# A two-layer graph network: three tiles of every two rounds fetched by single rows, index loads once per round

## The chip, the cores and the metric

The kernel runs on one core of a Trainium2 chip. The metric is the device time of one execution in microseconds (us); lower is better. The core has a matrix engine (TensorE, PE in the profile, its weight loads PEld), VectorE (DVE), ScalarE (ACT), GpSimd (POOL) and SyncE (SP), and 16 DMA engines that move data between its on-chip memory and HBM. Each engine runs its own instruction stream; semaphores tie the streams together. A name with a q behind it (SPq, ACTq, POOLq) is the engine's sequencer, which issues DMAs, loads registers and waits.

## What is computed

A graph has 12500 nodes with 256 features each (`x`) and 200000 edges (`src`, `dst`, sorted by `dst`). Cut to what matters:

```
def agg(h, eps):                      # segment_sum over the edges
    return (1 + eps) * h + segment_sum(h[src], dst, n)
h   = agg(x, eps1)                    # rows of 256 floats
h   = relu(relu(h @ W1a + b1a) @ W1b + b1b)
h   = agg(h, eps2)                    # rows of 512 floats
out = relu(h @ W2a + b2a) @ W2b + b2b
return layernorm(x + out)
```

All of it is float32. The kernel multiplies by W2a before the second aggregation (it is linear), so the first layer gathers rows of `x`, 1 KB each, and the second layer gathers rows of `hidden`, 2 KB each, which the first layer wrote.

## The kernel before

**Tiles, windows, rounds.** The edges are cut into tiles of 128. 14 tiles are a window (`TILES`), 4 windows a round (`WINS`), 28 rounds a layer (`ROUNDS`). For each tile the 128 source rows are brought on chip (`rows`), and PE multiplies them by a 128x128 one-hot matrix that DVE builds from the target indices (`onehot`), which adds them up by target node in `sum_ps`. A window's sum plus the node's own row becomes `z` (L954). After two windows (a half) the products follow: transposes (L648), the matrix products (L659, L684), with ScalarE copying and clamping between them (L764, L773, L767, L781). The last two tiles of a window (12 and 13) go another way: ScalarE and VectorE split them into a high and a low part (`split_high` L739, `split_low` L986).

**Who fetches the rows.** POOL gathers a tile with one indirect DMA (L506, in `gather_window`, L492) whose addresses come from `src_idx`. `rows` is a ring of 4 windows in the first layer and of 2 in the second, so POOL must wait until PE has summed the group of tiles that is overwritten (L501, L503). In each of the 26 middle rounds of a layer (kind `STEADY`) one tile, tile 11 of window 3 (`FETCH_J`, `FETCH_T`), is not gathered by POOL: its 128 rows come by 128 single DMAs of one row each into the buffer `fetched`. `fetch_rows` (L324) loads row addresses into registers and issues one DMA for each; SP issues 80 of them in four chunks of 20, ACT 48 in chunks of 8, 16, 8, 16. The addresses are computed by DVE at the start of the round (L1026), from `fetch_idx`, which SP loads a round ahead. PE waits for all 128 rows (L615) before that tile's matmul. In the first and the last round POOL gathers all tiles; the last window of a layer has only 9.

**Index loads.** SP loads `src_idx` and `dst_idx` by window: 14 and 15 columns, into one slot for each of the 4 windows (L341, L345). A slot may be overwritten once PE has summed the window of the round before, so SP waits for that sum ahead of each pair of loads (`round_loads`, L379 to L383).

**Order on the queues.** The order of each engine's stream is written out by hand. SP in a round (`round_steps`, L451): index loads of windows 2 and 3, chunk 0 of the rows, wait for all `z` of the round before, `own` loads, the store of window 0, (second layer: `resid` loads), chunk 1, the store of window 1, `fetch_idx`, index loads of windows 0 and 1 of the next round, chunk 2, store, chunk 3, store. ACT in a half (`half_steps`, L797): copies of the transposes, first clamps, `split_high` of one window, second clamps, a chunk of 8 rows, copies of the products, `split_high` of the other window, a chunk of 16 rows; in the second layer `normalize` stands in the place of the second clamps and copies. Both layers use loops of one round each (L476, L553, L711, L828, L1024), with the body written once.

Of the kernel before, what the change touches and what calls it, by code (L numbers as in the profile page):

```python
# [39 lines left out]
P = 128  # L40
# [28 lines left out]
SP_ROWS = sum(SP_CHUNKS)  # L69
EARLY = 4  # L70
# [19 lines left out]
def build(nc, x, src, dst, src_tiles, dst_tiles, w1a, b1a, w1b, b1b, w2a, b2a, w2b, b2b, eps1, eps2, out):  # L90
    ctx = ExitStack()
    with ctx:
# [17 lines left out]
        fetched = sb("fetched", [P, F_HID])  # L110
        fetch_idx = sb("fetch_idx", [1, P], I32)
        fetch_at = sb("fetch_at", [1, P], I32)
# [3 lines left out]
        dst_idx = sb("dst_idx", [P, WINS, 1 + TILES], I32)  # L116
# [76 lines left out]
        src_loaded = [sem(f"src_loaded{j}") for j in range(WINS)]  # L193
        dst_loaded = [sem(f"dst_loaded{j}") for j in range(WINS)]
# [3 lines left out]
        fetch_idx_in = sem("fetch_idx_in")  # L198
        fetch_at_ready = sem("fetch_at_ready")
        fetch_landed = [sem(f"fetch_landed{k}") for k in range(P // ROWS_SEM)]  # L200
# [90 lines left out]
        FIRST, STEADY, LAST = range(3)  # L291

        def gathered(kind, j, t):

            if kind == LAST and j == WINS - 1:
                return t < LAST_TILES
            return not (kind == STEADY and j == FETCH_J and t == FETCH_T)

        def gathers_in(layer, kind, slot, to=WINS):
            return sum(slot_of(layer, j, t) == slot and gathered(kind, j, t) for j in range(to) for t in range(TILES))  # L300

        def gathers_to(layer, r, kind, j, t):

            slot, r0 = slot_of(layer, j, t), layer * ROUNDS
            count = layer * (gathers_in(0, FIRST, slot) + (ROUNDS - 2) * gathers_in(0, STEADY, slot)
                             + gathers_in(0, LAST, slot)) + gathers_in(layer, kind, slot, j + 1)
            if kind != FIRST:
                count += gathers_in(layer, FIRST, slot) + (r - r0 - 1) * gathers_in(layer, STEADY, slot)
            return 16 * count

        def fetches_to(r, layer):
            return r - 2 * layer
# [11 lines left out]
        def fetch_rows(eng, kind, p0, n, layer):  # L324
# [3 lines left out]
            starts = load_regs(kind, fetch_at[0:1, p0:p0 + n], (N_NODES - 1) * row,  # L328
                               "each row's DMA checks its own address in the table")
            for p, at in enumerate(starts, start=p0):  # L330
                eng.dma_start(fetched[p:p + 1, 0:F_TAB[layer]].bitcast(U8),  # L331
                              flat[bass.ds(at, row)].rearrange("(o b) -> o b", o=1)
                              ).then_inc(fetch_landed[p // ROWS_SEM], 16)

# [3 lines left out]
        def _(sp):  # L338
            def load_src(w, j):

                sp.dma_start(src_idx[:, j, :], src_tiles[:, bass.ds(w * TILES, TILES)]).then_inc(src_loaded[j], 16)  # L341

            def load_dst(w, j):

                sp.dma_start(dst_idx[:, j, :], dst_tiles[:, bass.ds(w * TILES, 1 + TILES)]).then_inc(dst_loaded[j], 16)  # L345
# [3 lines left out]
            for j in range(EARLY):  # L349
                load_src(j, j)  # L350
# [4 lines left out]
            with nc.allow_non_contiguous_dma(reason="one node of each window"):  # L355
# [4 lines left out]
                         .rearrange("(w s) -> w s", s=SPACING)[:, 0:P]).then_inc(cuts_in, 16)  # L360
            general = load_flag(sp)
# [12 lines left out]

            def round_loads(r, layer, first_round, windows=range(WINS)):
                for j in windows:
                    if not (layer == 0 and first_round):

                        sp.wait_ge(groups_summed, groups_after((r - 1) * WINS + j))  # L379
                        sp.nop(nofuse=True)  # L380
                    if not (layer == 0 and first_round and j < EARLY):
                        load_src(r * WINS + j - layer * N_WIN, j)
                    load_dst(r * WINS + j - layer * N_WIN, j)  # L383
# [17 lines left out]
            def load_fetch_idx(r, layer):  # L401

                at = ((r * WINS + FETCH_J - layer * N_WIN) * TILES + FETCH_T) * P
                sp.dma_start(fetch_idx[:, :], src[bass.ds(at, P)].rearrange("(a b) -> a b", a=1)).then_inc(fetch_idx_in, 16)

            for layer in range(2):
                F = F_TAB[layer]
                r0 = layer * ROUNDS
                round_loads(r0, layer, True)
# [31 lines left out]
                own_load(r0, layer)  # L441
                if layer:
                    load_nodes(resid, F_OUT, x, r0 * WINS, (0, 1), layer, resid_loaded)

                load_fetch_idx(r0 + 1, layer)
                round_loads(r0 + 1, layer, False, (0, 1))

                def fetch_chunk(n):
                    fetch_rows(sp, mybir.EngineType.SP, sum(SP_CHUNKS[:n]), SP_CHUNKS[n], layer)

                def round_steps(r, next_fetch=False, last=False):  # L451
                    round_loads(r, layer, False, (2, 3))
                    if not last:
# [9 lines left out]
                    if not last:  # L463
                        fetch_chunk(1)
# [7 lines left out]
                    if not last:  # L472
                        fetch_chunk(3)
# [589 lines left out]
```

## Time and profile before

| | |
|---|---|
| median of 3 runs | 3933.92 us (3930.18 to 3940.58) |
| the profiled execution | 3924.95 us |
| its span in the trace | 3923.2 us |
| busy: PE, POOL | 90%, 75% of the span |
| busy: PEld, DVE, ACT | 54%, 32%, 21% |
| moved by DMA | 726.19 MB, mean 185 GB/s |

The span is the time between the first and the last recorded instruction; 1.75 us of the execution's own time lie around it. POOL "busy" is the time in which it works out the addresses of a gather; the time in which its sequencer issues one is not counted as busy.

### The profile page before, as it was taken

What the parts mean: (1) busy time and instruction counts of PE and PEld (TensorE: products, weight loads), DVE (VectorE), ACT (ScalarE), POOL (GpSimd) and SP (SyncE); (2) the same over time, 40 slices, a digit from 0 to 9 for tenths busy, and PEclk for the clock granted to TensorE, in tenths of its full rate; (3) what the DMA queues carried; (4) which work ended last, traced back from release to release, by engine and by line L of the source; (5) the groups of instructions that cost most, each with busy time, mean ns of one, the idle gap of its engine ahead of it and who ended that gap; (6) DMA issues with size and microseconds to landing.
All of it is one profiled execution on the core that took longest, in us unless ns stands there. A gap on an engine that the chain in (4) does not pass through costs nothing.

```text
span 3923.2 us, 60407 instructions
## 1 busy us (share of the span) xinstructions
PE 3539.7 (90%) x12080; PEld 2133.7 (54%) x12080; DVE 1253.8 (32%) x4742; ACT 825.9 (21%) x1676; POOL 2930.8 (75%) x3083
## 2 busy tenths in 40 slices
PE   5998999899999988999889999999999999999998
PEld 4776667666666666766634444444444444444444
DVE  3222222222222222222223334343333434334343
ACT  1221222222222221222212122122121212122121
POOL 7777777777777777777567777777777777777776
PEclk9999999999999999999999999999999999999999
DMA  5444444444444444444368787787878778787886
GB/s 154 135 129 133 129 131 128 128 132 128 134 128 131 128 126 134 128 134 127 106 206 253 237 254 238 242 248 236 253 238 252 237 239 250 237 253 238 247 242 203
DMA packets 359815, 726.19 MB, mean 185 GB/s; under 512 B 131686, under 2 KB 178698, under 8 KB 359780
## 3 DMA queue, kind: packets, MB, share of 16 engines
q0 software_dynamic: 196736, 604.57, 52.0%
q1 hardware_dynamic: 154322, 114.25, 9.5%
q10 hardware_dynamic: 8722, 7.00, 0.6%
q14 instruction: 25, 0.20, 0.0%
q8 instruction: 10, 0.16, 0.0%
HBM read 681.49 MB, written 44.04 MB: 185 GB/s over the span
## 4 chain that ended last, share of the span: by engine, by line
POOL 65%; issue 21%; PE 9%; DMA 2%; POOLq 1%; ACTq 1%; DVE 0%; ACT 0%; SPq 0%; DVEq 0%
POOL rows L506 65%; PE a_ps L659 3%; PE sum_ps L618 3%; PE b_ps L684 2%; DMA rows<-hidden,src_idx 1%; DMA rows<-in_x,src_idx 1%; POOLq L503 1%; DMA before_cut<-in_dst 0%; PE sum_ps L631 0%; POOLq L504 0%; PE t_ps L648 0%; ACTq L331 0%; ACT zT L764 0%; ACTq L733 0%; POOLq L553 0%
## 5 line engine op out<-in xcount | busy, mean ns | idle before, releaser
L618 PE MATMUL sum_ps<-rows,onehot 128*128 128x256 f32 (+1 forms) x5260 | 1910.2, 500 | 192.8 <-DMA rows<-hidden,src_idx 95.1
L506 POOL DMA_INDIRECT rows<-hidden,src_idx x1537 | 1463.7, 952 | 500.9 <-issue 497.6
L506 POOL DMA_INDIRECT rows<-in_x,src_idx x1537 | 1465.7, 954 | 470.5 <-issue 463.0
L618 PEld LDWEIGHTS sum_ps<-rows,onehot 128*128 128x128 f32 x5260 | 940.5, 190 | 1043.4 <-DMA rows<-hidden,src_idx 520.2
L906 DVE TENSOR_SCALAR onehot<-iota,dst_rel 128x128 fp32r<-128x128 f32 x3375 | 697.2, 299 | 8.0
L954 DVE SCALAR_TENSOR_TENSOR z<-own,own_scale,sum_ps 128x256 f32<-128x256 f32 (+1 forms) x224 | 137.5, 614 | 1506.6 <-PE sum_ps L631 1493.0
L659 PE MATMUL a_ps<-aT,w1b_s 128*128 128x256 f32 x1792 | 396.0, 379 | 0.6 <-ACT aT L773 0.6
L684 PE MATMUL b_ps<-w2a_s,hT 128*128 128x512 f32 x896 | 393.8, 592 | 0.6 <-ACT hT L773 0.6
L659 PEld LDWEIGHTS a_ps<-aT,w1b_s 128*128 128x128 f32 x1792 | 340.4, 190 | 47.2 <-ACT aT L773 1.0
L684 PEld LDWEIGHTS b_ps<-w2a_s,hT 128*128 128x128 f32 x896 | 170.2, 190 | 191.3 <-issue 187.5
L659 PE MATMUL a_ps<-zT,w1a_s 128*128 128x256 f32 x896 | 228.8, 413 | 38.5 <-ACT zT L764 38.5
L995 DVE TENSOR_TENSOR low<-rows,a_ps 128x512 fp32r<-128x512 f32 x222 | 149.9, 686 | 272.8 <-ACT a_ps L756 272.8
L767 ACT ACTIVATE hT<-t_ps,b2a_s 128x256 f32<-128x256 f32 x224 | 94.2, 471 | 666.4 <-PE t_ps L648 666.4
L753 ACT ACTIVATE high<-rows 128x512 fp32r<-128x512 f32 x333 | 206.5, 620 | 80.2 <-DMA rows<-hidden,src_idx 80.2
L684 PE MATMUL b_ps<-w2b_s,hT 128*128 128x256 f32 x896 | 223.3, 392 | 0.0
L659 PEld LDWEIGHTS a_ps<-zT,w1a_s 128*128 128x128 f32 x896 | 175.3, 206 | 84.1 <-ACT zT L764 53.1
L631 PE MATMUL sum_ps<-high,onehot 128*128 128x256 f32 (+1 forms) x444 | 215.8, 496 | 0.0
L648 PE MATMUL t_ps<-ident,z 128*128 128x128 f32 x672 | 122.2, 298 | 100.3 <-DVE z L954 80.9
L995 DVE TENSOR_TENSOR low<-rows,t_ps 128x512 fp32r<-128x512 f32 x111 | 75.9, 684 | 391.6 <-ACT t_ps L756 391.5
L684 PEld LDWEIGHTS b_ps<-w2b_s,hT 128*128 128x128 f32 x896 | 161.0, 189 | 54.5 <-issue 37.2
L968 DVE TENSOR_TENSOR staged<-b_ps,resid 128x256 f32<-128x256 f32 x112 | 47.5, 424 | 419.7 <-DMA resid<-in_x 366.0
L773 ACT ACTIVATE hT<-a_ps,b1b_s 128x256 f32<-128x256 f32 x224 | 106.3, 474 | 333.8 <-PE a_ps L659 333.8
(72 smaller groups left out, 1477.3 us busy)
## 6 DMA issues: line engine op xcount, KB each, us to landing
fetched<-in_x SPq DMA_DIRECT2D x2080, 1.0 KB
fetched<-hidden SPq DMA_DIRECT2D x2080, 2.0 KB
hidden<-staged SPq DMA_DIRECT2D x112, 256.0 KB, 2.3
own<-hidden SPq DMA_DIRECT2D x112, 256.0 KB
rows<-in_x,src_idx POOLq DMA_INDIRECT x1537, 2.8
rows<-hidden,src_idx POOLq DMA_INDIRECT x1537, 4.0
fetched<-in_x ACTq DMA_DIRECT2D x1248, 1.0 KB
fetched<-hidden ACTq DMA_DIRECT2D x1248, 2.0 KB
```

What stands on the lines that cost most here:

```text
L506: pool.indirect_dma_start(out=rows_at(layer, j, t, t + 1), out_offset=None, in_=table[layer][0:N_NODES, :], in_offset=bass.IndirectOffsetO ...
L618: mm = nc.tensor.matmul(into, onehot[:, j % 2, 1 + t, :].bitcast(F32), tile, start=(t == 0 and not shared), stop=(cut_short and t == LAST_ ...
L631: mm = nc.tensor.matmul(into, onehot[:, j % 2, 1 + t, :], part(tile, layer, j, t, t + 1), start=False, stop=last)
L648: mm = nc.tensor.transpose(into[:, j * P:(j + 1) * P], z[:, j0 + j, k * P:(k + 1) * P], ident[:, :])
L659: mm = nc.tensor.matmul(a_ps[:, m % 2, 0:NODES_H], w[:, k, m * P:(m + 1) * P], inT[:, k, :], start=(k == 0), stop=(k == blocks - 1))
L684: mm = nc.tensor.matmul(into, hT[:, k, j * P:(j + 1) * P], w_last[layer][:, k, :], start=(k == 0 and layer == 0), stop=(k == MB - 1))
L753: nc.scalar.activation(part(high, layer, j, t0, t1).rearrange(form, t=t1 - t0), here, ACT.Copy).then_inc(high_done, 1)
L767: nc.scalar.activation(hT[:, k, :], t_ps[:, k % 2, 0:NODES_H], ACT.Relu, bias=b2a_s[:, k:k + 1]).then_inc(t_read, 1)
L773: nc.scalar.activation(to[:, m, :], a_ps[:, m % 2, 0:NODES_H], ACT.Relu, bias=bias[:, m:m + 1]).then_inc(a_read, 1)
L906: nc.vector.tensor_scalar(onehot[:, slot, t, :], iota[:, :], dst_rel[:, slot, t:t + 1], None, ALU.is_equal).then_inc(onehot_built, 1)
L954: nc.vector.scalar_tensor_tensor(out=z[:, j, 0:F], in0=own[:, j, 0:F], scalar=own_scale[:, layer:layer + 1], in1=sum_ps[:, j % 2, 0:F], op ...
L995: nc.vector.tensor_tensor(part(low, layer, j, t0, t1).rearrange(form, t=t1 - t0), rows_at(layer, j, t0, t1).rearrange(form, t=t1 - t0), hi ...
```

## The change

Rounds are now taken in pairs: of the 26 middle rounds of a layer, 13 are odd and 13 even (`PAIRS`). Tile 11 is fetched by single rows in window 2 of the odd round, and in windows 1 and 3 of the even round: 3 tiles in a pair of rounds in place of 2. Each has its own buffer, index row, address row and semaphores. POOL gathers the other 109 tiles of a pair. SP issues 76 of each tile's rows and ACT 52. Each walks a stream of rows in the order buffer 1, buffer 2, buffer 0 of the pair after: SP in 8 steps for a pair (28 or 29 rows each), between the same stores as before; ACT 39 rows in each half (first layer 4, 8 and 27; second layer 12 and 27). Registers are loaded at most 16 at a time. Buffer 0 of the first pair is fetched by SP alone ahead of the loop (`fetch_first`).

`src_idx` and `dst_idx` hold two rounds of 56 and 57 columns, and are loaded once per round, right behind the `own` loads, for the round after; there is no wait of their own ahead of them. DVE works out the addresses of the next tile of a buffer right behind the window that used the buffer. The loops run over pairs, with a body of two rounds; SP, ACT and DVE have the last pair written out once more behind the loop.

The core of the diff:

```diff
-FETCH_J, FETCH_T = WINS - 1, TILES - 3
+FETCHED = (((ODD, 2), (EVEN, 1), (EVEN, 3)), ((ODD, 2), (EVEN, 1), (EVEN, 3)))
+FETCH_T = TILES - 3
+STREAM = (((1, 0), (2, 0), (0, 1)), ((1, 0), (2, 0), (0, 1)))
-ROWS_SEM = 16
-SP_CHUNKS = (20, 20, 20, 20)
-ACT_CHUNKS = (8, 16, 8, 16)
+ROWS_SEM = 32
+SP_ROWS = (76, 76)
+SP_STEPS = 8
+ACT_CHUNKS = ((4, 8, 27), (0, 12, 27))
+MOST_REGS = 16
...
-        fetched = sb("fetched", [P, F_HID])
+        fetched = sb("fetched", [P, BUFFERS, F_HID])
-        src_idx = sb("src_idx", [P, WINS, TILES], I32)
+        src_idx = sb("src_idx", [P, 2, WINS * TILES], I32)
...
+                def round_steps(rd, ends=False):
+                    r = rd.r
+                    steady = rd.kind in (ODD, EVEN)
+                    k = 0 if rd.kind == ODD else SP_STEPS // 2
+                    if steady:
+                        fetch_step(k, rd.pair, ends)
                     sp.wait_ge(z_done, r * WINS)
                     sp.nop(nofuse=True)
                     own_load(r, layer)
+                    if rd.kind != LAST:
+                        load_src(r + 1 - r0, 1 - PARITY[rd.kind])
+                        load_dst(r + 1 - r0, 1 - PARITY[rd.kind])
...
                     store_windows(r - 1, (0,), layer)
                     if layer:
                         load_nodes(resid, F_OUT, x, (r - 1) * WINS, range(2, 2 + WINS), layer, resid_loaded)
-                    if not last:
-                        fetch_chunk(1)
+                    if steady:
+                        fetch_step(k + 1, rd.pair, ends)
                     store_windows(r - 1, (1,), layer)
-                    if next_fetch:
-                        load_fetch_idx(r + 1, layer)
-                    if not last:
-                        round_loads(r + 1, layer, False, (0, 1))
-                        fetch_chunk(2)
+                    if steady:
+                        fetch_step(k + 2, rd.pair, ends)
...
-            def gather_window(layer, w, j, r, kind):
-                pool.wait_ge(src_loaded[j], 16 * r + 16)
+            def gather_window(layer, j, rd):
+                w = rd.r * WINS + j
+                if j == 0:
+                    pool.wait_ge(src_loaded[PARITY[rd.kind]], idx_loads_to(layer, rd))
...
-                with pool.Fori(first + 1, last) as r:
+                with pool.Fori(0, PAIRS) as i:
+                    for rd in pair_rounds(layer, i):
                         for j in range(WINS):
-                            gather_window(layer, r * WINS + j, j, r, STEADY)
+                            gather_window(layer, j, rd)
```

## Rows read from the trace of the kernel before

**Rows 1.** The page: busy time of each engine, and the chain that ended last, by engine.

```profile
PE 3539.7 (90%) x12080; PEld 2133.7 (54%) x12080; DVE 1253.8 (32%) x4742; ACT 825.9 (21%) x1676; POOL 2930.8 (75%) x3083
...
POOL 65%; issue 21%; PE 9%; DMA 2%; POOLq 1%; ACTq 1%; DVE 0%; ACT 0%; SPq 0%; DVEq 0%
```

**Rows 2.** The waits of POOL: us in total, times, longest us.

```profile
POOL rows L506 <- issue: 960.6, 3045, 32.6
POOL rows L506 <- PE sum_ps L618: 5.2, 17, 0.3
```

**Rows 3.** POOL's timeline: start us, us, instruction [idle before <- releaser].

```profile
4.48 1.16 POOL L506 DMA_INDIRECT rows<-in_x,src_idx  x1 [2.37 <-DMA src_idx<-in_src_tiles]
...
624.12 0.95 POOL L506 DMA_INDIRECT rows<-in_x,src_idx  x1 [0.30 <-issue]
...
1937.44 0.95 POOL L506 DMA_INDIRECT rows<-in_x,src_idx  x1 [0.30 <-issue]
1970.99 0.94 POOL L506 DMA_INDIRECT rows<-hidden,src_idx  x1 [32.60 <-issue]
...
3902.03 0.95 POOL L506 DMA_INDIRECT rows<-hidden,src_idx  x1 [0.30 <-issue]
```

**Rows 4.** DMA issues by line: count, KB of each, median us to landing.

```profile
rows<-in_x,src_idx POOLq DMA_INDIRECT x1537, 2.8
rows<-hidden,src_idx POOLq DMA_INDIRECT x1537, 4.0
...
fetched<-in_x SPq DMA_DIRECT2D x2080, 1.0 KB
...
fetched<-in_x ACTq DMA_DIRECT2D x1248, 1.0 KB
```

**Rows 5.** The chain that ended last, in order of time, early first layer: start us, us.

```profile
93.44 3.72 PE a_ps L659 x16
...
124.63 3.72 PE a_ps L659 x16
```

**Rows 6.** PE's timeline, the last full half of the second layer.

```profile
3879.84 0.66 PE L648 MATMUL t_ps<-ident,z 128*128 128x128 f32 x4 [0.84 <-DVE z L954]
...
3885.41 1.12 PE L618 MATMUL sum_ps<-rows,onehot 128*128 128x512 f32 x2 [0.72 <-DMA rows<-hidden,src_idx]
...
3897.93 0.79 PE L631 MATMUL sum_ps<-high,onehot 128*128 128x512 f32 x1
...
3899.72 7.89 PE L618 MATMUL sum_ps<-rows,onehot 128*128 128x512 f32 x18
3908.45 0.66 PE L648 MATMUL t_ps<-ident,z 128*128 128x128 f32 x4 [0.84 <-DVE z L954]
```

**Rows 7.** The waits of SP's queue: us in total, times, longest us.

```profile
SPq L380 <- PE sum_ps L631: 1262.8, 168, 26.8
```

**Rows 8.** SP's timeline around one chunk of 20 rows, first layer.

```profile
578.50 0.36 SPq L399 DMA_DIRECT2D hidden<-staged  x1
580.84 6.62 SPq L331 DMA_DIRECT2D fetched<-in_x  x20
588.40 0.38 SPq L399 DMA_DIRECT2D hidden<-staged  x1
```

**Rows 9.** ACT's timeline, end of a half of the first layer.

```profile
591.05 5.29 ACTq L331 DMA_DIRECT2D fetched<-in_x  x16
599.14 0.60 ACT L764 ACTIVATE zT<-t_ps 128x512 f32<-128x512 f32 x1 [8.49 <-PE t_ps L648]
```

**Rows 10.** ACT's timeline, end of a half of the second layer.

```profile
2697.16 4.41 ACTq L331 DMA_DIRECT2D fetched<-hidden  x14
2704.32 0.84 ACT L767 ACTIVATE hT<-t_ps,b2a_s 128x256 f32<-128x256 f32 x2 [6.77 <-PE t_ps L648]
```

**Rows 11.** The page's queues that carry instructions: packets, MB, share of 16 engines.

```profile
q14 instruction: 25, 0.20, 0.0%
q8 instruction: 10, 0.16, 0.0%
```

More of the change, by code:

```diff
@@ L295, in gathered @@
             if kind == LAST and j == WINS - 1:
                 return t < LAST_TILES
-            return not (kind == STEADY and j == FETCH_J and t == FETCH_T)
+            return not (t == FETCH_T and (kind, j) in FETCHED[layer])
         def gathers_in(layer, kind, slot, to=WINS):
[L300 to L308, printed above, removed]
-            return 16 * count
@@ L311, in fetches_to, with gathers_to @@
-        def fetches_to(r, layer):
-            return r - 2 * layer
+            return sum(slot_of(layer, j, t) == slot and gathered(layer, kind, j, t) for j in range(to) for t in range(TILES))
+        def gathers_to(layer, rd, j, t):
+            slot = slot_of(layer, j, t)
+            in_pair = [gathers_in(n, ODD, slot) + gathers_in(n, EVEN, slot) for n in range(2)]
+            count = layer * (gathers_in(0, FIRST, slot) + PAIRS * in_pair[0] + gathers_in(0, LAST, slot))
+            count += gathers_in(layer, rd.kind, slot, j + 1)
+            if rd.kind != FIRST:
+                count += gathers_in(layer, FIRST, slot) + rd.pair * in_pair[layer]
+            if rd.kind == EVEN:
+                count += gathers_in(layer, ODD, slot)
+            return 16 * count
@@ L813, in half_steps @@
                     else:
-                        split_high(a, r, kind)
-                        if fetching:
-                            fetch_chunk(0 if j0 else 2)
+                        split_high(a, rd)
+                        if steady:
+                            fetch_chunk(1, q, rd.pair, ends)
                         normalize(h, j0)
-                        split_high(b, r, kind)
-                    if fetching:
-                        fetch_chunk(1 if j0 else 3)
-                first, last = r0, r0 + ROUNDS - 1
+                        split_high(b, rd)
@@ L823, in _, with round_halves @@
+                    if steady:
+                        fetch_chunk(2, q, rd.pair, ends)
+                def round_halves(rd, ends=False):
+                    half_steps(2 * rd.r - 1, 2, rd, rd.r - 1, ends)
+                    half_steps(2 * rd.r, 0, rd, rd.r, ends)
+                first, last = first_round(layer), last_round(layer)
                 for j in range(HALF):
-                    split_high(j, first, FIRST)
+                    split_high(j, first)
                 if layer == 0:
@@ L834, in _ @@
+                with act.Fori(0, PAIRS - 1) as i:
+                    for rd in pair_rounds(layer, i):
+                        round_halves(rd)
+                for rd in pair_rounds(layer, PAIRS - 1):
+                    round_halves(rd, ends=True)
+                round_halves(last)
+                h = 2 * last.r + 1
                 copy_transposes(h)
@@ new lines, in round_sums @@
+                def round_sums(rd, ends=True):
+                    r = rd.r
+                    for j in range(WINS):
+                        result = None
+                        if j == 0:
+                            result = (2 * r - 1, 2, r - 1, resid_batches(r))
+                        elif j == HALF:
+                            result = (2 * r, 0, r, resid_batches(r))
+                        sums(rd, j, result=result)
+                        if (rd.kind, j) in FETCHED[layer] and not ends:
+                            fetch_start(FETCHED[layer].index((rd.kind, j)), rd.pair + 1)
@@ new lines, in _ @@
+                first, last = first_round(layer), last_round(layer)
+                for b in range(len(FETCHED[layer])):
+                    fetch_start(b, 0)
+                for j in range(WINS):
+                    sums(first, j, reused=(layer == 1),
+                         result=(2 * first.r, 0, first.r, resid_batches(first.r)) if j == HALF else None)
+                with dve.Fori(0, PAIRS - 1) as i:
+                    for rd in pair_rounds(layer, i):
+                        round_sums(rd, ends=False)
```

310 lines of the change are left out of this document (177 added, 133 removed).

## The prediction

> **What bounds the kernel.** I read the page first. PE is the busiest engine, 90%, but the chain that ended last lies 65% on POOL and 21% on "issue", and only 9% on PE [rows 1]. So the busy shares point to the wrong engine. The waits of POOL say why the chain lies there: in the whole run POOL waited for PE's sums 5.2 us [rows 2], and its other 960.6 us of idle time are "issue", some 0.3 us ahead of each of 3045 gathers, with one exception of 32.6 us. POOL's timeline shows it plainly: gathers follow each other without a break, 0.95 us of work and 0.30 us of issue [rows 3]. In the first layer the first gather begins at 4.48 and the last at 1937.44, 1537 in all [rows 3, 4]: 1932.96 / 1536 = 1.2585 us from one to the next. In the second layer they run from 1970.99 to 3902.03: 1931.04 / 1536 = 1.2572 us. That twice the bytes per row cost the same says that POOL's own work per gather sets the pace, and not the transfer. The 32.6 us between the layers, and what follows the last gather, do not hang on the number of gathers.
>
> A round with 55 gathers thus takes POOL 55 x 1.2585 = 69.2 us in the first layer and 69.15 us in the second. What does PE need? In the early first layer PE is on the chain, with no gather to wait for; the same product comes again after 124.63 - 93.44 = 31.19 us, a half, so 62.4 us a round [rows 5]. In the second layer I take the last half: from 3879.84 to 3908.45 are 28.61 us, 0.72 of them waiting for a gather. Its last window has 9 tiles: a full one has 3 more unsplit tiles (6 matmuls at 7.89 / 18 = 0.44 us, 2.6 us) and the split part, at most 3899.72 - 3897.93 = 1.8 us [rows 6]. That makes 28.61 - 0.72 + 2.6 + 1.8 = 32.3 us, at most 64.6 us a round. PE has 6.8 us a round to spare in the first layer and 4.5 in the second.
>
> **The gathers that go.** A pair of rounds has 109 gathers in place of 110, 13 pairs a layer: 13 gathers less in each. 13 x (1.2585 + 1.2572) = **32.7 us** less on POOL's path. POOL's round falls to 54.5 x 1.2585 = 68.6 us and 68.5 us, still above PE's 62.4 and 64.6.
>
> **POOL's waits.** Three of four waits for `src_idx` in a round go, and the index of the next round must now be there when the round starts. The waits ahead of the gathers do not show now (0.30 us ahead of every gather, [rows 3]), so dropping them is worth 0. The new loads stand behind the `own` loads at the start of the round before. In the steady state POOL is little ahead of PE, which waits for the newest gathers; so an index has most of a round, some 60 us, to land, where a gather lands in 2.8 to 4.0 us [rows 4]. Cost 0; if SP were late by more than that, POOL would stop with it. The first gather waits 2.37 us for its index [rows 3]; it is now one load of all 56 columns in place of the first of four. Between -0.5 and +0.5 us; I take 0.
>
> **SP.** Rows per round go from 80 to 114. A chunk of 20 takes from the end of one store, 578.86, to the next at 588.40: 9.54 us, or 0.48 us a row with register loads and gaps, of which issuing is 6.62 / 20 = 0.33 [rows 8]. 34 more rows cost at most 34 x 0.48 = 16.3 us. SP now waits 1262.8 us for PE ahead of the index loads, 22.5 us in each of 56 rounds [rows 7]; that wait is removed, and so is the work of 6 of 8 index loads. 22.5 - 16.3 - 0.6 (shorter round) leaves over 5 us. So SP does not become the bound. Buffer 1 is complete on SP in the third step of the odd round and is used in window 1 of the even one; buffer 2 in the second step of the even round, used in its last window; buffer 0 in the last step of the even round, used in the third window of the next. Each has 20 us or more. `fetch_first` puts 128 rows, 128 x 0.48 = 61 us at most, ahead of the second round's `own` loads, at a time when POOL has the ring of four windows filled ahead of PE. What it delays is PE, which catches POOL up at 6.8 us a round. Cost 0 on the path, with up to 3 us kept for the range.
>
> **ACT.** A half issues 39 rows in place of 24, and here the cover is thin. At the end of a half a chunk of 27 stands where one of 16 stood. In the first layer the 16 take 5.29 us and end at 596.34, and the next copy that PE waits for starts at 599.14 [rows 9]: 2.8 us of room. Eleven rows add 11 x 0.33 = 3.6 us, and one or two more groups of registers 1 to 2 us each (the gap ahead of SP's chunk, 2.0 us for 20, is the upper price, [rows 8]): 4.6 to 7.6 us. So in this half the copy comes 1.8 to 4.8 us late. In the second layer the chunk ends at 2701.57 and the copy starts at 2704.32 [rows 10], room 2.75 us: late by 1.9 to 4.9 us. I take the low end, since 16 registers and fewer cost less than 20. PE's round becomes 62.4 + 1.8 = 64.2 and 64.6 + 1.9 = 66.5 us, below POOL's 68.6 and 68.5. What hides it is PE's spare time; with the high end the second layer's 69.5 us would pass POOL's pace, which is a rival below.
>
> **DVE and the ends.** Three small address instructions stand ahead of the first window of each layer, in place of one per round; DVE then waits for PE anyway. The last round and the tail are as before. 0, with 2 us either way.
>
> **The sum.** -32.7 us. The profiled execution took 3924.95 us (span 3923.2, 1.75 around it), so its own time would become 3892.2. It lies 9.0 us below the median of the runs shown, 3933.92; against that median the forecast is **3901.2 us**, 0.8% faster.
>
> **The rivals.**
>
> *A: POOL's code no longer stays at hand (slower).* The loop bodies double. All instruction traffic of the run is 35 packets and 0.36 MB [rows 11], so 26 rounds a layer did not each fetch their code anew, and the gap ahead of a gather is 0.30 us throughout. If POOL's doubled body is fetched again at each jump back, 12 a layer, 24 in all, each costs between 0 (issued ahead, hidden behind gathers) and one read from memory, 2.8 us from issue to landing [rows 4]: up to 24 x 2.8 = 67 us, net +34.5, 3968 us. It decides from 32.7 / 24 = 1.36 us a jump. Against it: POOL's body has 109 gathers where SP's has 228 row DMAs, and the issue of gathers may run ahead far enough to cover a part. 7%.
>
> The Trainium skill (Runtime: NRT & Kernel Launch, "Instruction fetch mechanics") says that a jump back to code outside a window of two 16 KiB pages, 256 instructions each, stops the engine for a fetch. By that rule SP's body, with 228 row DMAs, falls out of the window, ACT's may, and POOL's does only if it straddles three pages. That the trace shows 35 packets in all agrees with bodies that fit before; no run shown here has one that does not.
>
> *B: ScalarE sets the second layer.* With the high end above, PE's round there is 69.5 us against 69.15 before: 26 x 0.35 = +9 us, and the first layer's -16.4 stays: -7, 3927 us. For it: less room than the chunk needs [rows 9, 10]. Against it: the price of a register group would have to be twice what I take, and PE's 64.6 is an upper value. 6%.
>
> *C: only one layer gains.* In the second layer the same bytes still move, now more of them by single rows; or rows come late. Then 3934 - 16.4 = 3917.5 us. Against it: equal gather times in both layers [rows 3]. 5%. The Trainium skill (DMA: Bandwidth & Descriptors, "Issuing engines are not separate DMA queues") says that DMAs of all engines share the same 16 engines, and that issuing elsewhere saves only the sequencer's time; here that time is just what bounds.
>
> *D: rows are not there when PE wants them, in both layers,* and the pace is SP's: nothing gained, 3934 us. 3%.
>
> **Chances and range.** The forecast as it stands 79%, A 7%, B 6%, C 5%, D 3%. A measurement of this kernel can tell about 0.3%, 12 us, from no change. Faster by more: the forecast and C, and a part of A, 85%. Within 0.3%: B, D and the middle of A, 8%. Slower: the rest of A, and B with both halves late, 7%. The unknown costs are 3 us and 2 us, the three runs spread by 10 us, and C belongs into the range: 3890 to 3918 us.
>
> **What would show it.** POOL: 1524 gathers a layer, 1.257 to 1.259 us apart, no gap over 0.4 us between first and last of a layer; a gap of 1 us or more once in a pair would be A, with more packets in the instruction queues. PE: waits for gathers still at the ends of windows; waits of ScalarE's copies for `t_ps` shrink to nothing in one half in two, and PE waits for ScalarE there; if PE's waits for gathers vanish in the second layer, it is B. Waits of PE for `fetched` beyond a few us would be C or D. SP's wait for PE is gone and a smaller one, for `z`, stands in its place. The forecast is wrong if fewer gathers do not shorten the span of POOL's gathers by 16 us in each layer.

## The result, and the profile after

| | before | after |
|---|---|---|
| median | 3936.99 us (4 runs, 3930.18 to 3940.58) | 4245.64 us (4 runs, 4240.36 to 4248.51) |
| profiled execution | 3924.95 us | 4245.1 us |
| its span | 3923.2 us | 4243.3 us |
| mean granted clock of TensorE | 0.986 | 0.915 |

The change makes the kernel slower: ratio 1.0785, interval 1.0765 to 1.0805. The forecast was 0.8% faster.

The page of the kernel after: busy time of each engine, the instruction queues, the chain that ended last by engine and by line.

```profile
PE 3562.4 (84%) x12080; PEld 2287.0 (54%) x12080; DVE 1249.9 (29%) x4752; ACT 822.9 (19%) x1676; POOL 2905.3 (68%) x3057
...
q14 instruction: 339, 2.78, 0.2%
q8 instruction: 14, 0.23, 0.0%
...
SPq 36%; PE 34%; issue 13%; ACTq 13%; ACT 2%; POOL 1%; DMA 1%; DVE 1%; POOLq 0%; DVEq 0%
SPq L366 18%; PE a_ps L718 17%; SPq L356 14%; PE b_ps L743 9%; ACTq L366 9%; PE sum_ps L677 7%; ACTq L356 3%; SPq L409 2%; SPq L428 1%; POOL rows L563 1%; ACT zT L824 1%; ACT t_ps L816 0%; PE sum_ps L662 0%; SPq L381 0%; DMA before_cut<-in_dst 0%
```

Against [rows 1]: POOL has gone from 65% of the chain to 1%. In its place stand SP's queue (the single rows at L366, the loads of their addresses into registers at L356) and PE with ACT's queue. The span grew by 320.1 us, and hardly any of it is work: PE is busy 22.7 us longer, its weight loads 153 us, the other three no longer than before. POOL now waits, where it waited 5.2 us for PE before [rows 2]. Its waits after (us in total, times, longest):

```profile
POOL rows L563 <- issue: 929.6, 2813, 71.1
POOL rows L563 <- DVE low L1069: 161.8, 59, 7.3
POOL rows L563 <- PE sum_ps L690: 152.4, 76, 3.9
POOL rows L563 <- PE sum_ps L677: 58.5, 90, 3.4
```

373 us of waits for a free place in the ring. POOL's timeline gives the account by layer, the first and the last gather of each:

```profile
5.51 1.16 POOL L563 DMA_INDIRECT rows<-in_x,src_idx  x1 [3.41 <-DMA src_idx<-in_src_tiles]
...
2109.53 0.94 POOL L563 DMA_INDIRECT rows<-in_x,src_idx  x1 [0.30 <-issue]
2181.60 0.94 POOL L563 DMA_INDIRECT rows<-hidden,src_idx  x1 [71.13 <-issue]
...
4213.56 0.94 POOL L563 DMA_INDIRECT rows<-hidden,src_idx  x1 [0.30 <-issue]
```

With [rows 3], the 320.1 us of span are: first layer 2104.0 for 1933.0 (+171.0); between the layers 72.1 for 33.5 (+38.5); second layer 2032.0 for 1931.0 (+100.9); the tail 29.7 for 21.2 (+8.6); the start +1.0. Taken by pairs of rounds of 109 gathers, 13 in a layer, the first three pairs of each layer last 137 to 142 us, as forecast (68.6 x 2 = 137.2). Then the first layer settles at 155.3 and the second at some 149, where 110 gathers took 138.4 before. The ring explains the delay: POOL runs up to four windows ahead in the first layer, and a loss of 18 us a pair shows on POOL only when that lead is used up.

**The first layer.** ACT's timeline at the ends of four successive halves:

```profile
1054.51 10.58 ACTq L366 DMA_DIRECT2D fetched<-in_x  x27
1065.20 0.60 ACT L824 ACTIVATE zT<-t_ps 128x512 f32<-128x512 f32 x1 [10.73 <-issue]
...
1091.27 9.99 ACTq L366 DMA_DIRECT2D fetched<-in_x  x26
1101.37 0.60 ACT L824 ACTIVATE zT<-t_ps 128x512 f32<-128x512 f32 x1 [11.30 <-issue]
...
1128.97 10.44 ACTq L366 DMA_DIRECT2D fetched<-in_x  x27
1139.52 0.60 ACT L824 ACTIVATE zT<-t_ps 128x512 f32<-128x512 f32 x1 [12.60 <-issue]
...
1167.24 11.78 ACTq L366 DMA_DIRECT2D fetched<-in_x  x27
1182.09 0.60 ACT L824 ACTIVATE zT<-t_ps 128x512 f32<-128x512 f32 x1 [17.32 <-issue]
```

In [rows 9] the copy waited for PE ("<-PE t_ps"). Here it waits for nothing but ACT's own queue ("<-issue"), in every half and not in one of two. In the first three it starts 0.1 us behind the last row; in the fourth 3.1 us lie between them (1179.02 to 1182.09), which is the jump back to the start of ACT's loop ("The kernel before with bodies of two rounds", below). PE's timeline at the same places:

```profile
1061.50 0.66 PE L707 MATMUL t_ps<-ident,z 128*128 128x128 f32 x4 [0.58 <-DVE z L1028]
1065.85 5.12 PE L718 MATMUL a_ps<-zT,w1a_s 128*128 128x256 f32 x16 [3.69 <-ACT zT L824]
...
1102.02 5.80 PE L718 MATMUL a_ps<-zT,w1a_s 128*128 128x256 f32 x16 [4.27 <-ACT zT L824]
...
1140.17 5.50 PE L718 MATMUL a_ps<-zT,w1a_s 128*128 128x256 f32 x16 [5.58 <-ACT zT L824]
...
1182.74 6.39 PE L718 MATMUL a_ps<-zT,w1a_s 128*128 128x256 f32 x16 [10.29 <-ACT zT L824]
```

PE waits 3.7 to 10.3 us. And the product behind the wait takes 5.1 to 6.4 us where it took 3.72 [rows 5], the same 16 matmuls.

**The second layer.** SP's timeline, one step of rows between two stores:

```profile
2742.51 0.39 SPq L428 DMA_DIRECT2D out<-staged  x1
2746.76 12.72 SPq L366 DMA_DIRECT2D fetched<-hidden  x29
2760.42 0.39 SPq L428 DMA_DIRECT2D out<-staged  x1
```

From the end of one store to the start of the next 17.5 us for 29 rows, 0.60 a row; before, 9.54 us for 20, 0.48 a row [rows 8]. From the start of the store to the first row are 4.25 us, in which the store is issued and the registers are loaded; before they were 2.34. The loads themselves, from the trace's list of one line's instructions (count: shortest/median/longest ns), and one load of 16 addresses alone:

```profile
L356 SPq TENSOR_LOAD <-fetch_at x472: 920/2626/3864, 45.9 to 4118.9; - x158
L356 ACTq TENSOR_LOAD <-fetch_at x381: 455/1297/3631, 99.8 to 4130.1; - x191
...
L356 SPq TENSOR_LOAD <-fetch_at x1: 3582/3582/3582, 1054.3 to 1054.3; - x1
```

16 addresses take 3.6 us. In the kernel before, a load of 20 took 1.4 us:

```profile
L321 SPq TENSOR_LOAD <-fetch_at x208: 1192/1392/1927, 92.7 to 3820.4; - x104
```

### The profile page after: what moved, and what is told of

Same layout as the page of the kernel before. It is cut to its first block, busy times and chain, and to the rows that moved or that the text cites. A ratio compares the mean times of both kernels' runs of the same rounds, so it can differ in the third digit from the quotient of the medians.

```text
span 4243.3 us, 66025 instructions
## 1 busy us (share of the span) xinstructions
PE 3562.4 (84%) x12080; PEld 2287.0 (54%) x12080; DVE 1249.9 (29%) x4752; ACT 822.9 (19%) x1676; POOL 2905.3 (68%) x3057
## 4 chain that ended last, share of the span: by engine, by line
SPq 36%; PE 34%; issue 13%; ACTq 13%; ACT 2%; POOL 1%; DMA 1%; DVE 1%; POOLq 0%; DVEq 0%
SPq L366 18%; PE a_ps L718 17%; SPq L356 14%; PE b_ps L743 9%; ACTq L366 9%; PE sum_ps L677 7%; ACTq L356 3%; SPq L409 2%; SPq L428 1%; POOL rows L563 1%; ACT zT L824 1%; ACT t_ps L816 0%; PE sum_ps L662 0%; SPq L381 0%; DMA before_cut<-in_dst 0%
## 5 line engine op out<-in xcount | busy, mean ns | idle before, releaser
L677 PE MATMUL sum_ps<-rows,onehot 128*128 128x256 f32 (+1 forms) x5208 | 1799.3, 496 | 30.3 <-DMA rows<-hidden,src_idx 23.3
L677 PEld LDWEIGHTS sum_ps<-rows,onehot 128*128 128x128 f32 x5208 | 999.4, 194 | 717.3 <-issue 574.8
L718 PE MATMUL a_ps<-zT,w1a_s 128*128 128x256 f32 x896 | 327.4, 544 | 299.9 <-ACT zT L824 299.9
L718 PEld LDWEIGHTS a_ps<-zT,w1a_s 128*128 128x128 f32 x896 | 249.5, 287 | 368.7 <-ACT zT L824 313.3
L707 PE MATMUL t_ps<-ident,z 128*128 128x128 f32 x672 | 136.1, 330 | 267.8 <-ACT hT L827 145.8
L707 PEld LDWEIGHTS t_ps<-ident,z 128*128 128x128 f32 x672 | 81.3, 159 | 328.4 <-ACT hT L827 167.6
L690 PE MATMUL sum_ps<-high,onehot 128*128 128x256 f32 (+1 forms) x444 | 204.2, 471 | 40.1 <-DVE low L1069 40.1
```

Of the source, the lines that this page charges most:

```text
L677: mm = nc.tensor.matmul(into, onehot[:, j % 2, 1 + t, :].bitcast(F32), tile, start=(t == 0 and not shared), stop=(cut_short and t == LAST_ ...
L690: mm = nc.tensor.matmul(into, onehot[:, j % 2, 1 + t, :], part(tile, layer, j, t, t + 1), start=False, stop=last)
L707: mm = nc.tensor.transpose(into[:, j * P:(j + 1) * P], z[:, j0 + j, k * P:(k + 1) * P], ident[:, :])
L718: mm = nc.tensor.matmul(a_ps[:, m % 2, 0:NODES_H], w[:, k, m * P:(m + 1) * P], inT[:, k, :], start=(k == 0), stop=(k == blocks - 1))
```

## The experiments

What sets the pair after might be the number of rows on SP, the long chunk on ACT, the slow loads, the doubled loop bodies, or the new order of the index loads. Eleven kernels go into these. The kernel before was timed again beside each, since chips differ a little: it took 3938.75 us on the chip of the first four, 3924.19 on that of the two with plain DMAs, the shifted rows and the second layer alone, and 3939.49 and 3928.27 beside the last ones. A ratio goes by the time beside it. "A pair" below is always the time that 109 gathers (110 where POOL gathers 110) take in POOL's timeline in the steady part of a layer.

### The loads begin at a multiple of four addresses

In the change the steps cut the rows wherever the eighth of 228 falls, so that a load begins at any address of `fetch_at`; before, all began at a multiple of four (16 bytes).

```diff
-ACT_CHUNKS = ((4, 8, 27), (0, 12, 27))
+ACT_CHUNKS = ((4, 8, 28), (0, 12, 28))
...
-    k * n // SP_STEPS, (k + 1) * n // SP_STEPS
+    k * (n // 4) // SP_STEPS * 4, (k + 1) * (n // 4) // SP_STEPS * 4
```

> The changed kernel, every register load starting at a multiple of 4 rows (SP steps of 28 or 32 rows, ACT chunks of 28). Theory M (misaligned loads): a load of 16 addresses takes 1.2 us when it starts at a multiple of 4 and 3.5 us otherwise. Now all SP loads of 16 take 1.2 to 1.4 us; SP is off the chain in the second layer, where a pair of rounds falls from 149 us to 137 to 141; in the first layer ACT's slow loads go (5 to 6 us a pair), 155 to about 150. 4245 - 13 x (5.5 + 10) = about 4045 us, 3990 to 4090. Theory F (code fetched again at each jump): nothing of it goes, 4230 to 4250. Theory R (too many rows on ACT): the first layer keeps about 150 us a pair.

Measured: 4025.58 us, ratio 1.0224 (1.0207 to 1.0241). 220 of the 309 us are gone. The second layer goes at 137.6 us a pair, POOL's pace; the first keeps 147.7. SP's loads:

```profile
L361 SPq TENSOR_LOAD <-fetch_at x448: 555/1063/1670, 46.4 to 3886.4; - x150
```

The median is 1.06 us where it was 2.63. So with fast loads most of the loss is gone, and all of the second layer's. In the first layer ACT's chunk of 28 is still too long; the copy still waits for ACT's queue:

```profile
1739.85 10.45 ACTq L371 DMA_DIRECT2D fetched<-in_x  x28
1750.41 0.60 ACT L829 ACTIVATE zT<-t_ps 128x512 f32<-128x512 f32 x1 [10.59 <-issue]
```

### The kernel before with loads that begin off a multiple of four

```diff
-SP_CHUNKS = (20, 20, 20, 20)
+SP_CHUNKS = (17, 20, 20, 23)
```

> The kernel before with SP chunks of 17, 20, 20 and 23 rows, so three of four register loads start off a multiple of 4. Theory M: the loads of 20 take about 4.4 us where they took 1.4, that of 23 about 5, that of 17 stays at 1.4; SP has 22 us a round to spare, so the time stays within 10 us of the kernel before. If loads depend on what went before them and not on the start, all stay at 1.2 to 1.6 us.

Measured: 3940.21 us, ratio 1.0004 (0.9994 to 1.0015). The time does not move, since SP has room there, but the loads do. The same instruction on the same buffer, of which three in four now begin at 17, 37 or 57:

```profile
L321 SPq TENSOR_LOAD <-fetch_at x208: 1209/4274/5253, 93.8 to 3836.7; - x104
```

20 addresses take 4.27 us in place of 1.39: 0.21 us a register for 0.07. That is the price by itself, with no change of the bodies, the buffers or the counts. (Whether a multiple of two would do was not tried.)

The Trainium skill (Runtime: NRT & Kernel Launch, "Instruction fetch mechanics") puts a register load at about 200 ns a register even in bulk; it speaks of the loads that the runtime adds to a kernel, and these here read a table on chip. The runs agree with that only for loads that begin off the multiple of four; the others are three times cheaper.

### Two tiles of a pair fetched, with all the rest of the change

```diff
-FETCHED = (((ODD, 2), (EVEN, 1), (EVEN, 3)), ...)
+FETCHED = (((ODD, 3), (EVEN, 3)), ((ODD, 3), (EVEN, 3)))
-SP_ROWS = (76, 76)
+SP_ROWS = (80, 80)
-ACT_CHUNKS = ((4, 8, 27), (0, 12, 27))
+ACT_CHUNKS = ((0, 8, 16), (0, 8, 16))
```

> The changed kernel with two tiles a pair (window 3 of both rounds), 80 rows on SP and 48 on ACT, loads of 20, 16 and 8 registers, all aligned; pair-long bodies and index loads once a round stay. POOL has 110 gathers a pair as before. Theory F: the instruction queues carry several hundred packets and a stall of 2 to 3 us a pair shows on ACT or SP; if it reaches the path the time is up to 13 x 2 x 3 = 78 us over the kernel before. Theory R or M: the number and alignment of rows was all of it, and the time is that of the kernel before, 3925 to 3945 us.

Measured: 3937.47 us, ratio 0.9999 (0.9989 to 1.0008). The index loads once per round, the waits that went, the new place of the rows on the queues and the bodies of two rounds together are worth nothing in this kernel, within 0.1%.

### The kernel before with bodies of two rounds

```diff
-                with pool.Fori(first + 1, last) as r:
-                    for j in range(WINS):
+                with pool.Fori(0, (ROUNDS - 2) // 2) as i:
+                    for odd in range(2):
+                        r = 2 * i + first + 1 + odd
+                        for j in range(WINS):
```

and so on all five engines.

> The kernel before with loop bodies of two rounds and nothing else changed. Theory F: instruction packets go from 35 to over 200, with gaps of about 2 us once a pair on the engines whose body is long; up to 50 us slower if they are on the path. Theories M and R: no change, 3925 to 3945 us.

Measured: 3934.80 us, ratio 0.9993 (0.9984 to 1.0003). The page's instruction queues:

```profile
q14 instruction: 290, 2.38, 0.2%
q8 instruction: 14, 0.23, 0.0%
```

35 packets before [rows 11], 304 here, 353 in the change: the code is fetched again, about ten packets more for each pass over a body. Here it costs nothing: the pair is 138.8 us (138.4 in the profiled execution before, which is 12 us faster than its median).

The time is there all the same, on queues that have room for it. A jump back is the branch at the end of a loop's body, and the first instruction behind it is the one at the body's start. Once in ACT's loop before, then once in ACT's of the change (first layer), then once in SP's of the change (second layer), each with the branch first (the end of the line tells when it started):

```profile
L828 ACTq COMPARE_BRANCH  x1: 45/45/45, 1045.9 to 1045.9; - x1
L828 ACTq FUSED_REGOPS  x1: 41/41/41, 1046.1 to 1046.1; - x1
```

```profile
L901 ACTq COMPARE_BRANCH  x1: 50/50/50, 1179.1 to 1179.1; - x1
L901 ACTq FUSED_REGOPS  x1: 59/59/59, 1182.0 to 1182.0; - x1
```

```profile
L531 SPq COMPARE_BRANCH  x1: 45/45/45, 2687.2 to 2687.2; - x1
L531 SPq FUSED_REGOPS  x1: 50/50/50, 2690.4 to 2690.4; - x1
```

0.2 us before, some 3 us in the change. Over the whole run the medians in the change are 3.1 us on ACT and 3.5 on SP, once in a pair, and 0.2 on POOL; in the kernel of this section they are 2.4 on ACT, 3.3 on SP, 3.0 on DVE and 0.2 on POOL. In the change they are no longer hidden. ACT's stands right ahead of the copy in one half of four, and there PE waits 10.3 us, where it waits 3.7 to 5.6 in the other three; SP's stands in a queue that waits for nothing in the second layer.

So rival A is refuted for POOL, whose jumps it priced, and holds for the two queues on which it was put at nothing. An estimate from these numbers: at most 12 x 3.1 + 12 x 3.5 = 79 of the 309 us. No run takes the jumps away and leaves the rest, so how much of this was on the path is not shown; the kernels below that reach POOL's pace still have both jumps, with room to hide them.

The rule that the prediction weighed there (the Trainium skill, Runtime: NRT & Kernel Launch, "Instruction fetch mechanics") has the engine stop for a fetch when it jumps back to code outside its window. It is borne out in the packets and in these gaps, and by it SP's body, and perhaps ACT's, would stall and POOL's hardly: so it came.

### ACT's single rows replaced by one plain DMA, then SP's

```diff
+SINGLE = (0, 76)          # and (76, 128) in the other kernel
...
-  fetch_rows(act, mybir.EngineType.Activation, b, p0, rows_n, layer)
+  fetch_block(act, b, p0, P - SP_ROWS[layer], layer)
```

> The changed kernel, its unaligned loads kept, but ScalarE's 52 rows of each tile come by one plain DMA of the first 52 rows of the table; so the right source rows are left out for them, the bytes stay. Theory Q (ACT's queue is the bound of the first layer, SP's that of the second): the first layer falls to 137 to 141 us a pair of rounds, the second stays at 146 to 150: 4245 - 13 x 16 = about 4037 us, 4010 to 4070. If SP bounds both layers, nothing changes by more than 40 us; if ACT bounds both, about 3910.

> The same with SP's 76 rows of each tile by one plain DMA of the first 76 rows of the table (the right source rows left out for them); ACT's 52 stay single and unaligned. Theory Q: the second layer falls to 137 to 142 us a pair, the first stays at 153 to 156: 4245 - 13 x 10 = about 4115 us, 4080 to 4150. If ACT bounds both layers: no change.

The plain DMA brings the first rows of the table, so both kernels leave out the right source rows for that share; the bytes stay. With its rows gone the queue's body is short, and its jump back takes 0.2 to 0.3 us again: each run takes out rows and jump together.

Measured: with ACT's rows out 4088.46 us, ratio 1.0422 (1.0406 to 1.0438); with SP's out 4119.93 us, ratio 1.0497 (1.0481 to 1.0514). The first missed its expectation by a little (4010 to 4070), and the reason is instructive. Pairs:

| | first layer | second layer |
|---|---|---|
| the change | 155.3 | 149 |
| ACT's rows out | 137, then 142.6 in the last pairs | 150 |
| SP's rows out | 155.9 | 137.0 |

Each queue bounds one layer, and the two do not mix: without ACT's rows the 155 are gone and the 149 stay, without SP's it is the other way round. The 142.6 are SP's own limit in the first layer: from 500 to 1900 us its queue waits 3.2 us in all. It is hidden behind ACT's in the change; I had not reckoned with it. The chain by engine, with ACT's rows out, and with SP's:

```profile
SPq 70%; issue 17%; PE 9%; DVE 1%; POOL 1%; DMA 1%; ACT 0%; ACTq 0%; POOLq 0%; DVEq 0%
```

```profile
PE 44%; POOL 26%; issue 13%; ACTq 12%; DMA 3%; ACT 1%; DVE 1%; POOLq 0%; SPq 0%; DVEq 0%
```

### More of the first layer's rows on SP, loads aligned

```diff
-SP_ROWS = (76, 76)
+SP_ROWS = (88, 76)
-ACT_CHUNKS = ((4, 8, 27), (0, 12, 27))
+ACT_CHUNKS = ((4, 8, 20), (0, 12, 28))
```

and the aligned steps of the first experiment.

> The kernel with aligned loads, and in the first layer 88 rows of a tile on SP and 40 on ACT (chunks of 4, 8 and 20), the second layer as it was (76 and 52). Theory R (what is left after alignment is that ACT's chunk of 28 rows outlasts the 8.5 us that ACT has at the end of a half in the first layer): the first layer goes from 148 us a pair to 137 to 141; 4026 - 13 x 9 = about 3910 us, 3895 to 3935. If a stall at the jump back is what is left, 4000 us or more stays.

Measured: 3892.09 us, 3924.19 before on the same chip, ratio 0.9917 (0.9904 to 0.9931). Both layers go at 137.1 to 137.2 us a pair, as expected, and the 32.1 us are what the prediction gave for 26 gathers (32.7). The time is 2.9 us below its range (3895 to 3935), which was reckoned from the other chip, where the kernel before takes 14.6 us more. The chain, and one end of a half on ACT:

```profile
POOL 46%; issue 19%; PE 14%; SPq 14%; DMA 4%; POOLq 1%; DVE 1%; ACT 0%; ACTq 0%; DVEq 0%
```

```profile
1751.45 7.41 ACTq L371 DMA_DIRECT2D fetched<-in_x  x20
1764.50 0.60 ACT L829 ACTIVATE zT<-t_ps 128x512 f32<-128x512 f32 x1 [12.93 <-PE t_ps L712]
```

The chunk ends 5.6 us ahead of the copy, and the copy waits for PE again. This version beats both kernels, the one before by 0.8%.

### The same shift without the alignment

```diff
-SP_ROWS = (76, 76)
+SP_ROWS = (88, 76)
-ACT_CHUNKS = ((4, 8, 27), (0, 12, 27))
+ACT_CHUNKS = ((4, 8, 18), (0, 12, 27))
```

> The changed kernel, with one thing changed: in the first layer SyncE fetches 88 of the 128 rows of a fetched tile and ScalarE 40 (76 and 52 in the change), ScalarE in chunks of 4, 8 and 18, and the loads of addresses still begin anywhere, not at a multiple of four. Theory (the slow loads are what makes both queues late, and work can't be moved between them without mending that): SyncE's queue, at 0.585 us a row, now sets the first layer as it does the second: a step of 32 or 33 rows takes 19 to 21 us, and a pair of rounds 150 to 165 us, about the 155.3 of the change; with the second layer unchanged at 149, 4190 to 4350. Rival (only the split between the two queues was wrong, and the price of the loads is minor): the first layer goes at the gathers' pace of 137 us a pair, with the second as it is, 4245 less 230, so 4000 to 4060.

Measured: 4325.11 us, ratio 1.0994 (1.0966 to 1.1023), slower than the change itself. The first layer's pair is 162 us and the chain lies 72% on SP's queue. The shift alone makes it worse; it pays only once a row is cheap. From 142.6 (76 rows, ACT's out) to 162 (88 rows) are 19.4 us for 36 rows of a pair, 0.54 a row, near the 0.60 of SP's timeline.

### The second layer alone

```diff
-FETCHED = (((ODD, 2), (EVEN, 1), (EVEN, 3)), ((ODD, 2), (EVEN, 1), (EVEN, 3)))
+FETCHED = (((ODD, 3), (EVEN, 3)), ((ODD, 2), (EVEN, 1), (EVEN, 3)))
```

with the first layer split as before and the loads aligned.

> Two tiles a pair in the first layer (80 and 48 rows), three in the second (76 and 52), all loads aligned. POOL loses 13 gathers in the second layer alone: 13 x 1.257 = 16.3 us. Theory R: the second layer runs at POOL's pace, 137.0 us a pair, and the time is 3938.8 - 16 = about 3922 us, 3915 to 3930. If pair bodies or ScalarE cost anything in the second layer: 3935 us or more.

Measured: 3906.57 us, ratio 0.9954 (0.9941 to 0.9968): 17.6 us less, where 13 gathers are 16.3 (and below the 3915 to 3930 expected, again by the chip). The pairs are 138.3 and 137.1. ACT's chunk of 28 in the second layer stands here and in the version above, at POOL's pace: it does not bound that layer.

### The wait of PE filled with useless matmuls

What was left open was why the first product after the wait is longer than 3.72 us. The filling matmuls need no new operand, and the product overwrites what they wrote.

```diff
-                def first_product(h):
+                def first_product(h, fill=False):
+                    if fill:
+                        for n in range(20):          # 8 in the second kernel
+                            nc.tensor.matmul(a_ps[:, 1, 0:NODES_H], ident[:, :], zT_fill, start=True, stop=True)
```

> The changed kernel, with one thing added: in the first layer, in every round of a pair and in the last round, TensorE gets 20 more matmuls of 128 columns into the product's own bank right before the first product of each half, which that product then overwrites; they need no new operand, so TensorE does them while it waits for the half's coefficients. Nothing of the result depends on them. In the changed kernel the first product of a half (16 matmuls) took 5.1 to 6.4 us after a wait of 3.7 to 10.3 us, at a granted clock of 0.89, against 3.7 us in the kernel before. Theory (the wait lowers the clock, and so the product is 2 us longer in each half): with the wait filled the product is back at 3.7 to 4.2 us, the clock of the first layer at 0.95 or more, and a pair of rounds falls from 155.3 to 147 to 150 us, which over 14 pairs is 75 to 115 us off: 4130 to 4170. Rival (the longer product has another cause, or the filling delays it as much as it speeds it up): the pair stays at 154 to 160 us, 4225 to 4310.

> The kernel with the filled wait again, with 8 filling matmuls in place of 20. (Their columns are 256, not 128, as the first expectation of it said.) The 20 took 8.8 us, longer than the mean wait of 6.3 us in a half: the first product was back at 3.6 to 3.7 us at a granted clock of 1.00, but TensorE was busy 98% of the time, and the pair went from 155.3 to 157.4 us: 2.0 us gained and 2.5 lost in a half. 8 take 3.5 us, less than any wait seen. Theory (the clock falls with the wait, and costs 2 us a half): a part of the wait of some 2.8 us on average stays, and the product comes back to 3.7 to 4.5 us, 1.2 to 2.0 us off a half: a pair of 147 to 150.5 us, 4165 to 4200. Rival 1 (any wait left lowers the clock as much): 155 us and no change, 4235 to 4255. Rival 2 (the product's time is not on the path): no change either, with the product at 3.7 to 4.5 us.

Measured with 20: 4302.73 us, ratio 1.0938 (1.091 to 1.0966), a pair of 157.4 us, and so a miss (147 to 150 expected): the filling, 8.8 us in a half, was longer than most waits. With 8, 3.6 us in a half: 4176.35 us, ratio 1.0625 (1.0604 to 1.0646), a pair of 150.3 us. From the window of 1000 to 1500 us: PE's line of the first product (mean ns of one, then the wait for `zT`), and the window's own line (busy time and count of PE, PEld, DVE, ACT and POOL, granted clock, DMA share, GB/s). First after, then 20 filled, then 8 filled:

```profile
L718 PE MATMUL a_ps<-zT,w1a_s 128*128 128x256 f32 x201 | 78.5, 574 | 82.2 <-ACT zT L824 82.2
```

```profile
1000.00:1500.00 500.00, 410.34 (x1618) 314.58 (x1617) 110.97 (x461) 94.90 (x187) 334.08 (x351) 0.89 0.40 116
```

```profile
L719 PE MATMUL a_ps<-zT,w1a_s 128*128 128x256 f32 x208 | 47.3, 380 | 5.1 <-ACT zT L828 5.1
```

```profile
1000.00:1500.00 500.00, 488.02 (x2135) 389.50 (x2134) 109.35 (x458) 97.11 (x192) 331.55 (x350) 1.00 0.40 115
```

```profile
L719 PE MATMUL a_ps<-zT,w1a_s 128*128 128x256 f32 x220 | 63.8, 454 | 32.1 <-ACT zT L828 32.1
```

```profile
1000.00:1500.00 500.00, 460.45 (x1937) 359.47 (x1936) 118.58 (x494) 103.21 (x205) 341.99 (x359) 0.96 0.41 119
```

The more of the wait is filled, the higher the granted clock (0.89, 0.96, 1.00; 1.00 is the level of 2.4 GHz, and a mean below it is mixed with 1.2) and the shorter the matmul (574, 454, 380 ns; 379 is that of matmuls in unbroken work). With 8, the profile counts 864 matmuls more than in the change, and the kernel is faster: 1.6% by the ratios, 63 us (69 between the medians, which come from two chips). So the clock's fall behind each wait was on the path. Over the three whole pairs from 1028.8 to 1496.4 us of the change the product takes 6.2 us on average, 2.5 more than 3.72; the 8 fillings gave back 1.25 us a half (a pair of 150.3 for 155.3) and left the rest, with a product of 4.6 us on average, just above the 3.7 to 4.5 expected. The Trainium skill (TensorE: Matmul & The Clock Gate, "Part 1: The HAM clock gate") says that the throttled state is the default and activity releases it; the three windows agree.

## Why the prediction was wrong

**What bounds the kernel before, and what the gathers are worth: right.** With both queues put in order, 26 gathers less gave 32.1 us, for 32.7; in one layer 17.6, for 16.3.

**POOL's waits, the index loads, DVE: right at 0.** Two fetched tiles with all the rest of the change came out at 0.9999. The first gather began 1.0 us later, 0.5 more than its bound.

**"So SP does not become the bound": the step that failed, and the whole of the second layer.** 34 rows x 0.48 = 16.3 us had to fit in 22.5. The 0.48 came from a chunk whose load begins at a multiple of four, as all loads of the kernel before do, and the change moves where they begin: a row then costs 0.60. My "at most" was the same row's price, so it was no bound at all: all the loads shown were of one kind, and the trace had none of the kind that the change makes. The room was smaller too. 22.5 us was the mean of both layers with their ends; in the middle of the second layer (2500 to 3900 us, 20.2 rounds) the wait was 19.6 us a round:

```profile
SPq L380 <- PE sum_ps L631: 396.5, 40, 13.8
```

After, SP's queue waits for nothing in that stretch. Its own work in a round went from 69.2 - 19.6 - 1.9 (other waits) = 47.7 us to the whole 74.5, 26.8 more, where I had 16.3 less the index loads that go. Some 10 of it are the slow loads: 18 in a pair, 2.2 us each on average for 1.1 with the loads aligned. 1.8 is the jump back. Without the slow loads the round's work is some 64 us, under POOL's 68.5, and with the loads aligned the layer indeed went at POOL's pace.

**ACT late "in this half": the step that failed in the first layer, in two ways.** The first is a cover counted twice. I let one half in two be late and had the other keep its slack, of which PE's waits for gathers were a part; but the forecast also spent those waits, as the "spare time" of 6.8 us a round that hides the delay. Once a half is late these waits shrink, the slack in the next half with them, and ACT is late there too. The kernel with aligned loads bears this out: its chunk is late in 50 of 56 halves, though a load of registers costs no more there than I took (1 us). The second is size. 4.6 to 7.6 us more for the chunk gave a copy 1.8 to 4.8 us late, and I took 1.8. Over the three whole pairs PE waits for `zT` 6.0 us on average, for 0.7 before: 5.3 late, above even the upper end. Here too the loads are misaligned: halves of 39 rows begin off the multiple of four, and a load of 16 registers or fewer takes up to 3.6 us on ACT, where I took 1 to 2. And 3.1 us a pair of ACT's lateness are the jump back, which I priced on POOL alone.

**PE's matmuls at a constant speed: a term that was missing.** A wait that grows lowers the granted clock for the work behind it, 2.5 us a half. So 31.2 + 5.3 + 2.5 = 39.0 us a half, 155.9 a pair, which is what PE takes in these three pairs; the layer's settled pair on POOL is 155.3, for the 128.4 that the prediction gave PE.

**Whatever makes PE the late one also costs at the ends of a layer.** The prediction took these at 0, too. At the end of the first layer POOL is done while PE still has the ring to sum: 72.1 us between the layers, for 33.5, and 71.9 with the loads aligned, where PE was late in the first layer as well; 29.7 where POOL sets the pace. With 171.0 and 100.9 in the layers, 8.6 in the tail and 1.0 at the start that is the 320.

**The rivals.** A was right about the fetches and wrong about the engine: POOL's jumps cost nothing, SP's and ACT's 3 us each. B named ScalarE, but in the other layer and at 0.35 us a round over POOL's old pace, where it was 77.6 less 69.2, 8.4 us. D named SP, and was priced as "nothing gained": I let a queue that becomes the bound stop just at the old pace, when nothing holds it there. No rival put either queue over the old pace by its own count of rows, which is where a time above 4000 us lay. The signs asked for in the prediction did come: in the first layer PE's waits for gathers are gone, and PE waits for ScalarE.

## What to carry to other kernels

A price per item taken from a trace holds only for items of the same form; ask what the change does to the alignment and the size of each piece, and if the trace has no such piece, treat the margin as unknown. When a queue is given 40% more work to save 0.8%, reckon the pace that it would set by itself, in every layer, at twice the price seen. Slack that is another engine's waiting may be spent once; and PE kept waiting pays again in the work behind the wait. A cost that one run shows as nothing, as the jump back in a longer loop, may only be hidden there; look for it in the queue that the change brings to its limit.

## What the runs showed of the hardware that was not expected

- A load of registers from on-chip memory costs 0.07 us a register when it begins at a multiple of four addresses (20 in 1.39 us) and 0.21 when it does not (20 in 4.27 us).
- Bodies of two rounds raise the instruction packets from 35 to 304 and stop ACT (first layer) and SP at each jump back for 2.4 and 3.3 us, where it was 0.2, and POOL no longer than before; in a kernel with room on those queues this costs nothing, within 0.1%.
- Useless matmuls of 3.6 us in front of a product, in a wait of 6.0 on average, made the kernel 1.6% faster.
